# Prologue pieces one per score, a third difference buffer, transposes of the identity before prologue scores

## What was changed

The tiles of the signs are numbered anew, so that the key, value and first query tile are adjacent; their magnitudes, scales and signs are taken together, and the first query tile has a load of its own. The other three query tiles follow behind the first three projections. The first score no longer has the fourth projection ahead of it; projections, the values' transposes and the transposes of the output weights' signs each stand behind a plain score of their own. From the second plain score of the prologue on, PE makes four 128x128 transposes of the identity into the bank that the score then overwrites. The differences of the feed-forward weights have three buffers for w and two for the mean (before: two and two); the first tile is loaded in the prologue, and the magnitudes are written over the difference. Five tiles of means are loaded before attention ends (before: four). The slices at which work of the next sequence and of the differences is done are set anew, and the first sequence's output projection comes two slices sooner. What is computed for the outputs is the same.

```diff
-QT, KTILE, VTILE, OT = 0, 4, 5, 6
+KTILE, VTILE, QT, OT = 0, 1, 2, 6
...
-LATER = (None, 3, 0, 0)
-XT_AT, SPLIT_AT, STATS_AT, AGGR_AT = 0, 1, 14, 18
-NORM_AT = (24, 26, 28, 30)
+LATER = (None, 2, 0, 0)
+XT_AT, SPLIT_AT, STATS_AT, AGGR_AT = 0, 1, 18, 22
+NORM_AT = (24, 25, 27, 28)
...
-SELECT_AT = (2, 7)
-INVERT_AT, ATTENDED_AT = 27, 9
-PROJECT_AT = (22, 24, 26, 28)
+SELECT_AT = (6, 11)
+INVERT_AT, ATTENDED_AT = 27, 12
+PROJECT_AT = (20, 22, 24, 26)
...
-DIFF_AT = tuple(range(5, 112, 8))
+DIFF_AT = tuple(range(8, 113, 8))
...
-RING = 4
+RING, RING_HERE = 5, 4
...
-    WEIGHT_SETS = ((KTILE, 2), (QT, 4), (OT, 4))
+    WEIGHT_SETS = ((KTILE, 3), (QT + 1, 3), (OT, 4))
...
-    FIRST_LOADS, FIRST_POOL = 8 * 16, 10 * 16
+    FIRST_LOADS, FIRST_POOL = 12 * 16, 6 * 16
     VT_BANK = 6
-    WARM = 40
+    WARM, FILL = 40, 4
...
-    TOTALS_SLICE, MEANS_SLICE, COEFF_SLICE = 119, 120, 121
+    TOTALS_SLICE, MEANS_SLICE, COEFF_SLICE = 121, 122, 123
...
+        def load_difference(e, part):
+
+            if part == 0:
+                if e >= 3:
+                    sp.wait_ge(facc_ok, 3 * (e - 2))
+                    sp.wait_ge(fsgn_ok, 3 * (e - 2))
+                load_tile(e, wn[e % 3], (w1, w3, w2), fw_in[e % 3])
+            else:
+                if e >= 2:
+                    sp.wait_ge(fd_ok, 3 * (e - 1))
+                load_tile(e, mn[e % 2], (m1, m3, m2), fw_in[e % 3])
...
-        sp.dma_start(w_nat[:, QT:QT + 4, :], q_w.rearrange("(t p) c -> p t c", p=P)).then_inc(w_in[1], 16)
+        sp.dma_start(w_nat[:, QT, :], q_w[0:P, :]).then_inc(w_in[1], 16)
+        sp.dma_start(w_nat[:, QT + 1:QT + 4, :], q_w.rearrange("(t p) c -> p t c", p=P)[:, 1:, :]).then_inc(w_in[2], 16)
         sp.wait_ge(xT_ok, KT)
         for t0 in range(0, TT, 2):
             load_tokens(1, t0, 2)
-        sp.dma_start(w_nat[:, OT:, :], o_w.rearrange("(t p) c -> p t c", p=P)).then_inc(w_in[2], 16)
+        sp.dma_start(w_nat[:, OT:, :], o_w.rearrange("(t p) c -> p t c", p=P)).then_inc(w_in[3], 16)
...
+        sp.wait_ge(qh_ok, 1)
+        first_keys(sp, 1, slot_in[0])
+        first_keys(sp, 2, slot_in[0])
         sp.wait_ge(qh_ok, 2)
         for part in range(2):
             first_heads(sp, part, 0, slot_in[0])
         store_item(0, 0)
         store_item(0, 1)
+        load_difference(0, 0)
+        load_difference(0, 1)
...
-            if g == 0:
-                load_difference(0, 0)
-                load_difference(0, 1)
-            elif g % 2 == 1 and g // 2 + 1 < IT:
+            if g % 2 == 1 and g // 2 + 1 < IT:
                 load_difference(g // 2 + 1, 0)
-            elif g % 2 == 0 and g // 2 < IT:
+            elif 0 < g // 2 < IT and g % 2 == 0:
...
-            if g >= GROUPS - 4:
-                e = g - GROUPS + 4
-                sp.wait_ge(facc_ok, 3 * (IT - 1 + e // 2))
-                sp.wait_ge(fsgn_ok, 3 * (IT - 1 + e // 2))
+            if g >= GROUPS - RING:
+                e = (4, 1, 0, 3, 2)[g - GROUPS + RING]
+                last = (IT - 3, IT - 2, IT - 2, IT - 1, IT - 1)[g - GROUPS + RING]
+                if e in (1, 3):
+                    sp.wait_ge(fd_ok, 3 * (last + 1))
+                else:
+                    sp.wait_ge(facc_ok, 3 * (last + 1))
+                    sp.wait_ge(fsgn_ok, 3 * (last + 1))
                 load_tile(e, stage[e], (m1, m3, m2), m_in[e])
...
-        pool.wait_ge(qh_ok, 1)
-        first_keys(nc.gpsimd, 1)
-        first_keys(nc.gpsimd, 2)
         pool.wait_ge(ql_ok, 1)
-        first_keys(nc.gpsimd, 0)
+        first_keys(nc.gpsimd, 0, first_in)
         pool.wait_ge(qh_ok, 2)
-        for part in range(2):
-            first_heads(nc.gpsimd, part, 1, first_in)
+        first_heads(nc.gpsimd, 1, 1, first_in)
+        pool.wait_ge(ql_ok, 2)
+        first_heads(nc.gpsimd, 2, 1, first_in)
+        for t in range(2):
+            norm_tokens(1, t)
         guard_item(0, 3)
+        norm_tokens(1, 2)
+        split_item(0, 3)
         pool.wait_ge(v_ok, 1)
         fill_values(0)
         fill_values(1)
-        split_item(0, 3)
+        norm_tokens(1, 3)
         guard_item(0, 4)
         split_item(0, 4)
-        for t in range(TT):
-            norm_tokens(1, t)
         guard_item(0, 5)
 
         def difference(e, k):
 
             if k == 0:
-                pool.wait_ge(fw_in[e % 2], 96 * (e // 2 + 1))
-            nc.gpsimd.tensor_tensor(wn[e % 2][:, k, :], wn[e % 2][:, k, :], mn[e % 2][:, k, :], ALU.subtract).then_inc(fd_ok, 1)
...
+            nc.gpsimd.tensor_tensor(wn[e % 3][:, k, :], wn[e % 3][:, k, :], mn[e % 2][:, k, :], ALU.subtract).then_inc(fd_ok, 1)
...
+        act.wait_ge(w_in[1], 16)
+        magnitude(QT)
         act.wait_ge(wstat_ok, 1)
-        for m in (KTILE, VTILE):
+        for m in (KTILE, VTILE, QT):
             sign_tile(m)
-        act.wait_ge(w_in[1], 16)
-        for m in range(QT, QT + 4):
-            magnitude(m)
-        for m in (KTILE, VTILE):
+        for m in (KTILE, VTILE, QT):
             signs_out(m)
...
-                    nc.scalar.activation(mn[e % 2][:, k - 3, :], wn[e % 2][:, k - 3, :], ACT.Abs,
+                    nc.scalar.activation(wn[e % 3][:, k - 3, :], wn[e % 3][:, k - 3, :], ACT.Abs,
...
         guard(0)
+        guard(1)
         lo_item(0)
-        guard(1)
         lo_item(1)
+        weight_scales(1)
+        output_scales(slice(QT + 1, OT))
         for t in range(TT):
             token_stats(1, t)
         token_means(1)
-        guard(2)
...
+            if nn == 1:
+                guard(2)
             if nn in SELECT_AT:
                 select_item(0, 3 + SELECT_AT.index(nn))
             if nn == 5:
                 weight_scales(2)
                 output_scales(slice(OT, WTILES))
-            if nn == 8:
+            if nn == 9:
                 split_shift(0)
...
-        output_stats(TT - 1)
...
+                if first:
+                    pe.wait_ge(xl_ok, kt + 1)
...
-        for m in (KTILE, VTILE):
+        for m in (KTILE, VTILE, QT):
...
-        transpose_signs(QT)
-        pe.wait_ge(signs_ok, 1)
-        for kt in range(KT):
-            pe.wait_ge(xl_ok, kt + 1)
-        first_item(0)
         pe.wait_ge(signs_ok, 3)
+        project_item(0, 0, 4, first=True)
         first_item(1)
         first_item(2)
-        transpose_signs(QT + 1)
-        transpose_signs(QT + 2)
-        pe.wait_ge(signs_ok, 4)
-        first_item(3)
-
-        def output_signs():
-            pe.wait_ge(v_ok, 1)
-            for m in range(OT, WTILES):
-                transpose_signs(m)
-            pe.wait_ge(oscale_ok, 2)
+        for m in (QT + 1, QT + 2, QT + 3):
+            transpose_signs(m)
+
+        def output_factors():
...
+            if 0 < nn < S_AHEAD:
+                for c in range(FILL):
+                    tr(BANK[2 * jj][:, c * P:(c + 1) * P], ident[:], ident[:])
...
-            if nn == 1:
-                transpose_signs(QT + 3)
-                pe.wait_ge(signs_ok, 5)
+            if nn == 2:
+                pe.wait_ge(signs_ok, OT)
+                first_item(3)
+            if nn == 4:
                 transpose_values_in(0, VT_BANK)
-            if nn == 3:
-                pe.wait_ge(signs_ok, OT)
+            if nn == 6:
                 first_item(4)
-            if nn == 6:
-                output_signs()
-            if nn == 8:
+            if 7 <= nn < 11:
+                pe.wait_ge(v_ok, 1)
+                transpose_signs(OT + nn - 7)
+            if nn == 9:
                 pe.wait_ge(yq_ok, 5)
                 transpose_maxima(0)
-            if nn == 9:
+            if nn == 11:
+                output_factors()
+            if nn == 12:
                 first_item(5)
...
```

More of the change, by code:

```diff
@@ L127, in decoder_layer @@
     mid = region(until_c)
-    stage = [mid(f"stage{p}", [P, 3, HID]) for p in range(RING)]
-    wn, mn = stage[0::2], stage[1::2]
+    stage = [mid(f"stage{p}", [P, 3, HID]) for p in range(RING_HERE)]
     v_sb = mid("v_sb", [P, GROUPS, TT, HEAD_DIM])
@@ L147, in decoder_layer @@
     probs = [mid(f"probs{s}", [P, REP, SEQ]) for s in range(TT)]
-    mid("below_late", [P, 1280])
+    stage.append(mid("stage4", [P, 3, HID]))
+    wn, mn = stage[0::2], stage[1::2]
     with ExitStack() as scope:
@@ L205, in decoder_layer @@
     x_in = sems("x_in", BATCH)
-    w_in = sems("w_in", 3)
+    w_in = sems("w_in", 4)
     scl_in = sem("scl_in")
@@ L253, in decoder_layer @@
     u_out = sems("u_out", 2)
-    fw_in = sems("fw_in", 2)
+    fw_in = sems("fw_in", 3)
     fd_ok = sem("fd_ok")
@@ L316, in decoder_layer @@
     LAG = 4
-    MT = KTILE + 2
     CREDIT = 4
@@ L350, in first_heads, with first_keys @@
                           src[HEAD_DIM * (2 * h + jj):HEAD_DIM * (2 * h + jj + 1)].bitcast(FP32)).then_inc(done, 16)
-    def first_keys(eng, part):
+    def first_keys(eng, part, done):
         src = (q_lo, q_hi, q_hi)[part][0]
@@ L356, in first_keys @@
             r = HALF * h + HEAD_DIM * part
```

(109 more changed lines are left out.)

## The program it belongs to

```python
def bitnet_linear(x, weight, scale_param):
    s = jnp.maximum(jnp.mean(jnp.abs(weight), axis=1), 1e-08)
    binary_w = jnp.sign(weight / s[:, None])
    y = jnp.einsum('bsi,oi->bso', x, binary_w)
    y = y * (s * scale_param)[None, None, :]
    return jnp.nan_to_num(y, nan=0.0, posinf=1000000.0, neginf=-1000000.0)
...
scores = jnp.einsum('bhqd,bhkd->bhqk', q, k) / np.sqrt(HEAD_DIM)
attn = jax.nn.softmax(scores, axis=-1)
out = jnp.einsum('bhqk,bhkd->bhqd', attn, v)
...
def _binary_diff_weight(w, base):
    d = w - base
    coeff = jnp.mean(jnp.abs(d))
    return base + coeff * jnp.sign(d)
...
h = jax.nn.silu(gate) * up
...
x = x + attention(layernorm(x))
x = x + feed_forward(layernorm(x))
```

## Baseline

| what | value |
|---|---|
| median of 3 runs | 1043.14 us (1037.54 to 1047.61) |
| the profiled execution's own time | 1045.2 us |
| its span in the trace | 1043.4 us |
| mean granted TensorE clock | 0.955 |
| PE busy | 967.9 us (93%) |
| DVE busy | 712.9 us (68%) |
| ACT busy | 553.3 us (53%) |
| POOL busy | 301.7 us (29%) |

### Profiler output for the unedited kernel

The page is one execution under the profiler, slowest core; times in us unless marked ns, Lnnn a source line. Parts: engine busy times, 40 slices in busy tenths (PEclk is TensorE's granted clock), DMA queues, the critical chain, the costliest instruction groups (busy, mean ns, idle before and its releaser), DMA issues.

```text
span 1043.4 us, 14700 instructions
## 1 busy us (share of the span) xinstructions
PE 967.9 (93%) x4962; PEld 625.4 (60%) x4962; DVE 712.9 (68%) x946; ACT 553.3 (53%) x1078; POOL 301.7 (29%) x310
## 2 busy tenths in 40 slices
PE   6478989999989998898789999999999999999997
PEld 5233443344334433333457888888888888888886
DVE  4666878689978796685785558845686457864443
ACT  4436878888888887784673322233213232232231
POOL 3455537654665432324401110101101111111110
PEclk8768989999999998898999999999999999999999
DMA  5417557467645676632383000340003300220001
GB/s 181 136 26 207 149 146 198 146 195 186 201 121 157 186 190 180 201 98 83 103 291 127 1 1 1 106 141 0 0 0 123 123 0 0 69 93 0 0 0 41
DMA packets 77684, 109.74 MB, mean 105 GB/s; under 512 B 6720, under 2 KB 30272, under 8 KB 77632
## 3 DMA queue, kind: packets, MB, share of 16 engines
q1 hardware_dynamic: 76768, 108.09, 34.4%
q10 hardware_dynamic: 416, 0.66, 0.2%
q0 software_dynamic: 448, 0.33, 0.2%
HBM read 75.17 MB, written 32.77 MB: 103 GB/s over the span
## 4 chain that ended last, share of the span: by engine, by line
PE 72%; POOL 7%; DVE 5%; DMA 4%; issue 4%; SPq 4%; ACT 3%; ACTq 0%; DVEq 0%; POOLq 0%
PE psum L1597 15%; PE psum L1598 15%; PE psum L1599 15%; PE psum L1501 7%; PE psum L1491 6%; PE psum L1475 4%; PE psum L1395 3%; DMA stage<-in_L_ffn_mean_w_dram 2%; PE psum L1396 2%; POOL xn L693 2%; PE psum L1512 1%; PE psum L1513 1%; DVE stage L1309 1%; POOL stage L757 1%; DVE nmx L1147 1%
## 5 line engine op out<-in xcount | busy, mean ns | idle before, releaser
L1147 DVE TENSOR_REDUCE nmx<-psum 128x2 f32<-128x1024 f32 x256 | 305.0, 1221 | 84.9 <-PE psum L1475 82.5
L975 ACT ACTIVATE probs<-psum 128x512 f32<-128x512 f32 x512 | 270.6, 600 | 57.6 <-PE psum L1491 57.1
L1597 PE MATMUL psum<-fxh,wh 128*128 128x512 f32 x448 | 175.3, 391 | 2.2 <-DVE wl L1320 2.2
L837 POOL CAST dh<-w2T 128x512 fp32r<-128x512 f32 (+1 forms) x56 | 50.8, 909 | 430.7 <-PE psum L1599 393.6
L1598 PE MATMUL psum<-fxl,wh 128*128 128x512 f32 x448 | 175.0, 391 | 0.0
L1599 PE MATMUL psum<-fxh,wl 128*128 128x512 f32 x448 | 174.9, 391 | 0.0
L1491 PE MATMUL psum<-q_slot,k_slot 50*128 50x512 f32 x512 | 155.4, 485 | 18.1 <-ACT probs L975 13.7
L1491 PEld LDWEIGHTS psum<-q_slot,k_slot 50*128 50x128 f32 x512 | 67.4, 192 | 139.0 <-ACT probs L975 69.7
L1501 PE MATMUL psum<-probs,v_slot 128*32 128x512 f32 x1024 | 144.3, 637 | 0.0
L1327 DVE TENSOR_TENSOR gate<-gate,psum 128x512 f32<-128x512 f32 x56 | 38.4, 686 | 133.8 <-PE psum L1599 131.5
L1033 ACT ACTIVATE hh<-gate 128x512 fp32r<-128x512 f32 x56 | 35.4, 632 | 162.2 <-DVE gate L1327 162.2
(11 more groups left out here) (133 smaller groups left out, 1315.7 us busy)
## 6 DMA issues: line engine op xcount, KB each, us to landing
stage<-in_L_ffn_mean_w_dram SPq DMA_DIRECT2D x84, 256.0 KB, 4.4
q_slot<-q_stack SPq DMA_DIRECT2D x62, 192.0 KB, 3.3
stage<-in_L_ffn_w_dram SPq DMA_DIRECT2D x42, 256.0 KB, 5.2
q_stack<-q_hi SPq DMA_DIRECT2D x32, 256.0 KB
weighted_values<-u_sb SPq DMA_DIRECT2D x32, 256.0 KB, 3.9
k_slot<-k_stack SPq DMA_DIRECT2D x62, 96.0 KB, 3.6
q_stack<-q_lo SPq DMA_DIRECT2D x16, 256.0 KB
an<-weighted_values SPq DMA_DIRECT2D x16, 256.0 KB
```

The costliest lines, as they stand in the source:

```text
L837: nc.gpsimd.tensor_copy(dh[parity][:], w2T[:, bass.ds(src, 1), :].rearrange("p o c -> p (o c)")).then_inc(dh_ok, 1)
L975: nc.scalar.activation(probs[kt][:, j, :], BANK[ring_bank(("score", g, kt, j))], ACT.Exp, scale=HEAD_DIM ** -0.5).then_inc(exp_ok, 1)
L1147: v.tensor_reduce(column, pair, AX.X, ALU.max, negate=True).then_inc(s_max, 1)
L1597: mm(o, lhs_hi, rhs_hi, start=first, stop=False)
```

## Measured

Faster: a run takes 3.6% less time than it did.

The changed kernel took 1006.57 us (median of 4 runs, 1003.87 to 1009.97), the kernel before 1045.38 us in the same comparison (1037.54 to 1048.86). The ratio is 0.9641 with a 95% interval of [0.9576, 0.9705]: 3.6% faster. The profiled execution has a span of 1008.1 us and a mean granted clock of 0.973 (before: 1043.4 us and 0.955).

A forecast was written before the change was run, and what follows sets the result against it. Around the change the prediction held TensorE not to be the limit; in the fourteen-score stretch it counted 17.1 us of VectorE maxima. Gains of 5, 6, 3 and 4 us sum to 18, less 2, giving 1027 us, range 1015 to 1038.

The forecast's parts named there:

- The first score starts 5 us earlier: Prologue: own load for the first query tile and a projection started piece by piece bring the first score 5 us sooner.
- The stretch of fourteen scores takes 26 us in place of 32, so 6 us: Prologue, first to fourteenth score: 17.1 us of maxima, about 6 us of other work and some waits; 6 us gained.
- The fillers (four transposes of the identity before a score) are hidden, and may hold the clock up: Prologue scores: four fillers, about 0.5 us, hidden while VectorE has the other banks; they may keep the clock up.
- The late difference load on the chain is worth 3 us: Attention, from 85.60 us: a 6.53 us stage-tile load goes, but projections behind it have other waits, so 3 us.
- The output projection two slices sooner and five mean tiles ahead are worth 4 us: End of attention and the loop behind it: earlier output scaling and five mean tiles loaded ahead gain 4 us.
- 2 us off for what attention swallows: Attention: its other waits (exp, loads) swallow part of the 18 us sum, so 2 us are taken off.
- The other way, that the early loads and fillers take all back: Prologue: early loads delay group 1's scores, fillers lengthen scores, nearly all comes back; 1048 us, no separate chance given.

## Review

### Why the prediction was wrong in size

The prediction gave 1027 us, 1015 to 1038; the kernel took 1006.57 us. The direction was right; the gain of 39 us was more than twice the 16 us that were forecast.

**The main cause of the measured gain is the new distance between the load of a weight difference and its use, and the step that missed is the one that priced it at 3 us.** For each tile of the feed-forward weights, w and its mean are loaded and GpSimd takes the difference in attention, between pieces of its other work. Put alone into the kernel before, the third buffer for w with the later slices and the first tile's early load took it from 1041.0 to 1021.5 us (ratio 0.9793, interval 0.9746 to 0.9840), some 2.5 us of which are the fifth tile of means loaded ahead. Taken out of the changed kernel, with that tile left in, it cost somewhat less (1020.3 against 1006.6 us, 1.6% by ratios). So it is 14 to 20 us of the 39; the prologue's new order is the next in size. GpSimd's wait for these loads was 66.7 us in the kernel before, 16.9 us after, 19.9 us with this part alone and 66.2 us with this part taken out.

Step by step:

- *The first score starts 5 us earlier*: 6.7 us (30.75 against 37.46 us). Right, and a little more.
- *The stretch of fourteen scores takes 26 us in place of 32, so 6 us*: it takes 26.6 us, but the 32.2 us were misread. The row of TensorE's timeline at 69.67 us is the sixteenth score; the fourteenth started at 67.41, so the stretch was 30.0 us, and the step gave 3.4. Together the two steps gave 10.1 us at the fourteenth score (10.5 at its maximum), where 11 were forecast: the sum is near by the luck of two misses that cancel. The prologue's new order with the fifth tile of means, and without the rest of the change, measured 10 us (ratio 0.990, interval 0.983 to 0.997).
- *The fillers (four transposes of the identity before a score) are hidden, and may hold the clock up*: both are so, but no gain can be told. Without them the granted clock from 40 to 60 us was 0.66 in place of 1.00, and the kernel took 1007.4 us against 1006.6 (0.5% more by ratios, with intervals that overlap).
- *The late difference load on the chain is worth 3 us, because the projections behind it have other waits*: wrong by a factor of about five. The page before has 66.7 us of waits of GpSimd for these loads, in eleven waits, and gives GpSimd 7% of the chain of waits. I priced one of them. The chain itself passes through a second one in attention:

```profile
386.47 8.85 DMA stage<-in_L_ffn_mean_w_dram
```

The load of 6.53 us that was priced made one stall of TensorE of 4.48 us, and the slower pieces behind it added 1.3 us; with the difference part alone, slice 12 (four exponentials of ScalarE are a slice) came 7.4 us sooner, from a start at slice 8 only 0.7 us sooner. No other wait took the place of this one: from 95 to 105 us TensorE was busy for 6.19 us before and for 10.00 with this part alone. Three later waits for these loads reached TensorE too, as stalls of 2.12, 2.77 and 2.28 us, the last through ScalarE; with the four, 11.7 us of TensorE's waits in the kernel before end, and with the difference part alone none of them is left. Part of the rest is the lower clock behind a stall: with the difference part taken out of the changed kernel, slices 32 to 36 ran at 0.69 and took 16.3 us, against 12.7 us at 1.00 in the changed kernel. How the rest of the 20 us divides was not measured apart, nor what the third buffer would do without the later slices. With only the first tile's loads put back behind the prologue the kernel took 1001.9 us, so the early load is not what gains.

- *The output projection two slices sooner and five mean tiles ahead are worth 4 us*: near it, as far as the traces tell. From the last slice to the first feed-forward matmul it was 5.0 us (42.3 to 37.3), 2.5 of it the tile's. The last eleven slices grew by 6.8 us (42.5 to 49.3), where TensorE now waits for VectorE's output scaling, and the twenty slices before them shrank by 10.4. With all the moved slices put back, the stretch from slice 96 to that matmul was 1.6 us longer than in the changed kernel, and the kernel took 1009.6 us, not told apart from the change.
- *2 us off for what attention swallows*: nothing can be seen to be swallowed. With the prologue's order alone the lead was 11.0 us at the fourteenth maximum and 16.2 us at the last slice of the trace.
- *The other way, that the early loads and fillers take all back*: it did not happen. The changed kernel waits 1.2 us for group 1's keys, and with the loads moved back it doesn't; the times are 1006.6 and 1001.9 us, with ranges that overlap.

The granted clock has a part in all of this. The windows 0 to 100 and 100 to 500 us, before, then after (length, busy time and number of instructions of PE, its weight loads, DVE, ACT and POOL, then the granted clock, the DMA share and GB/s):

```profile
0.00:100.00 100.00, 68.56 (x332) 40.97 (x333) 59.67 (x91) 49.03 (x96) 50.20 (x67) 0.79 0.47 141
100.00:500.00 400.00, 372.71 (x2239) 159.13 (x2242) 311.85 (x337) 325.83 (x670) 190.35 (x179) 0.95 0.56 160
```

```profile
0.00:100.00 100.00, 85.68 (x478) 50.56 (x479) 70.48 (x105) 59.54 (x117) 52.08 (x68) 0.86 0.54 157
100.00:500.00 400.00, 373.69 (x2298) 162.59 (x2296) 325.10 (x369) 337.15 (x690) 192.84 (x180) 0.97 0.60 171
```

There are two levels, 1.2 and 2.4 GHz, so a mean of 0.955 over 1043.4 us is 2 x 0.045 x 1043.4 = 94 us at the lower one; after it is 2 x 0.027 x 1008.1 = 54 us. What these 40 us were worth in all was not isolated. Runs of one kernel differ in it too: with the first tile's loads put back behind the prologue, the four runs go from 1000.95 us at a mean clock of 0.984 to 1013.13 us at 0.963, that is 12 us for some 43 us more at the lower level. By that the 40 us would go with about 11 us of time (estimate, and stalls that lower the clock cost time of their own).

The Trainium skill, "TensorE: Matmul & The Clock Gate", section "HAM oscillation — how this bites in real kernels", describes a kernel in which each wait for data puts the array back to the lower clock, so that the next stretch of matmuls starts cold. The stall before 98.8 us, with the slow pieces behind it, agrees. What a low clock costs is another question: without the fillers it was 0.66 in place of 1.00 over 20 us, and that moved the end by less than can be measured.

### What to carry to other kernels

When an engine that is only 29% busy stands in the chain of waits, look at what it waits for in its own program order: a piece of background work with a late load, placed ahead of foreground work, stops both. Go through all of its waits, not only the one that the chain shows, and follow each to the busiest engine; the way can lead through a third engine, as here through ScalarE. Here 66.7 us of GpSimd's waits came to four stalls of TensorE, and behind such a stall it ran at the lower clock for a while. Give the load more distance, with a buffer more if need be, before anything is done on the busiest engine. Fill work that raises the clock is worth something only where TensorE is what the others wait for. And count the events before a stretch is measured: the row taken for the fourteenth score was the sixteenth's.

### What the runs showed that I had not expected

- Four transposes of the identity per score raised the granted clock from 0.66 to 1.00 over 20 us, and the kernel was not measurably faster.
- Behind a stall of 4.48 us, 256-column matmuls started 0.21 us apart (99.16 to 100.44 us, granted clock 0.50), in place of 0.11 to 0.12 (104.26 to 104.94 us, granted clock 1.00).
- The first tile's loads, asked for 33 us earlier, in the prologue, gained nothing: with them back in group 0 the kernel took 1001.9 us against 1006.6, with ranges that overlap.
